# A graph-attention and transformer kernel: additive scores in 32 rows of the array, beside the attention's small products, and new orders on all engines

### Which function is being tuned?

```python
def gat_heads(x, adj, W, a):                      # W: [H,F,O], a: [H,2O]
    Wh = jnp.einsum('bnf,hfo->bhno', x, W)
    f1 = jnp.einsum('bhno,ho->bhn', Wh, a[:, :O])
    f2 = jnp.einsum('bhno,ho->bhn', Wh, a[:, O:])
    e = f1[:, :, :, None] + f2[:, :, None, :]     # the additive scores
    e = jnp.where(e > 0, e, 0.01 * e)
    e = jnp.where(adj[None, None] > 0, e, -1e9)
    return jnp.einsum('bhnm,bhmo->bhno', jax.nn.softmax(e, axis=-1), Wh)

def L0(x, adj):
    h = elu(gat_heads(x, adj, W_heads, a_heads))  # 4 heads of 256
    h = transpose(h, (0, 2, 1, 3)).reshape(B, N, -1)
    out = elu(gat_heads(h, adj, W_out[None], a_out[None])[:, 0])
    y = maximum(out @ w1 + b1, 0) @ w2 + b2 + out
    return layernorm(y) * ln_gamma + ln_beta

def L1(h, adj):                                   # 8 heads of 32
    q, k, v = (split_heads(h @ W.T + b) for W, b in ((Wq, bq), (Wk, bk), (Wv, bv)))
    scores = where(adj == 0, -inf, einsum('bhqd,bhkd->bhqk', q, k) / sqrt(32))
    return merge(einsum('bhqk,bhkd->bhqd', softmax(scores), v)) @ Wo.T + bo

x = layernorm(x + L0(x, adj))
x = layernorm(x + L1(x, adj))
```

### Which lines change?

- `LOW` goes from 32 to 16 and `HALF` from 64 to 32: the two halves of `add_scores` take rows 0 to 31 and 32 to 63 of the array. The masks of the low rows and the layout of the score weights follow.
- In TensorE's loop `add_scores` stands between `mha` and `qk_scores`; before it stood between two transposes. The order of the other products changes too: `k`, `q` and `x1_t` go from stage C to D, `gat_0` from B to A (they run at the end of one iteration instead of in the next), and both of the attention's transposes are in the iteration of their scores.
- The PSUM places are given out anew, and the orders on ScalarE, VectorE and GpSimd follow.
- At the start the split of the score weights and the first score rows come ahead of the splitting of `W_heads`.
- `warm` adds TensorE products whose results nobody reads: `ident` with `ident` into a PSUM place, one to eight of them at ten places near the start and in the end part. `keep_busy`, the same with `ones`, changes in two calls.

```diff
--- before.py
+++ after.py
@@ -59,72 +59,68 @@
 SLOPE = 0.01
 EPS = 1e-5
 LAGS = {"X": 0, "A": 1, "B": 2, "D": 3, "C": 4, "E": 5, "O": 6}
-LOW = 32
-HALF = 64
+LOW = 16
+HALF = 32
...
 PRODUCTS = [
-    ("qk_probs_t_0", "d0", "E", "qk_pt_ready_0"), ("add_scores_0", "b6", "A", "leaky_0"),
-    ("add_scores_1", "b5", "A", "leaky_1"), ("x1_t", "b4", "C", "x1_t_low"), ("h_t", "b7", "D", "h_t_ready"),
-    ("gat_0", "d0", "B", "gat_ready_0"), ("k", "b4", "C", "k_ready"), ("q", "d1", "C", "q_ready"),
-    ("ffn1", "b5", "D", "hid_high"), ("mha_t", "b7", "E", "mha_t_low"), ("qk_scores_0", "d0", "C", "qk_exp_0"),
-    ("qk_scores_1", "d1", "C", "qk_exp_1"), ("wh2_1", "b4", "B", "wh2_ready_1"),
-    ("wh2_0", "b6", "B", "wh2_ready_0"), ("v", "b4", "C", "v_ready"), ("f2_t", "b5", "B", "f2_t_ready"),
-    ("ffn2", "b6", "D", "y_ready"), ("add2_scores", "b4", "B", "add2_sum_f"), ("wh_0", "d0", "A", "wh_ready_0"),
-    ("p_t_0", "b7", "A", "p_t_ready_0"), ("p_t_1", "b6", "A", "p_t_ready_1"), ("wh_1", "d1", "A", "wh_ready_1"),
-    ("p2_t", "d0", "B", "p2_t_ready"), ("proj", "b7", "E", "y2_ready"), ("gat2", "b6", "B", "gat2_ready"),
-    ("qk_probs_t_1", "d0", "C", "qk_pt_ready_1"), ("f_t", "b7", "X", "f_t_low"),
-    ("gat_1", "d1", "A", "gat_ready_1"),
+    ("h_t", "d0", "D", "h_t_ready"), ("mha_t", "b5", "E", "mha_t_low"), ("add_scores_0", "b6", "A", "leaky_0"),
+    ("add_scores_1", "b4", "A", "leaky_1"), ("qk_scores_0", "d0", "C", "qk_exp_0"),
+    ("qk_scores_1", "d1", "C", "qk_exp_1"), ("wh2_1", "b7", "B", "wh2_ready_1"), ("ffn1", "b6", "D", "hid_high"),
+    ("wh2_0", "b4", "B", "wh2_ready_0"), ("wh_0", "d0", "A", "wh_ready_0"), ("f2_t", "b4", "B", "f2_t_ready"),
+    ("ffn2", "b5", "D", "y_ready"), ("wh_1", "d1", "A", "wh_ready_1"), ("add2_scores", "b7", "B", "add2_sum_f"),
+    ("qk_probs_t_0", "d0", "C", "qk_pt_ready_0"), ("p_t_0", "b5", "A", "p_t_ready_0"),
+    ("proj", "b6", "E", "y2_ready"), ("p_t_1", "b7", "A", "p_t_ready_1"),
+    ("qk_probs_t_1", "d1", "C", "qk_pt_ready_1"), ("v", "b5", "C", "v_ready"), ("p2_t", "b7", "B", "p2_t_ready"),
+    ("gat_0", "d0", "A", "gat_ready_0"), ("gat2", "b6", "B", "gat2_ready"), ("x1_t", "b7", "D", "x1_t_low"),
+    ("gat_1", "d1", "A", "gat_ready_1"), ("k", "b5", "D", "k_ready"), ("q", "b4", "D", "q_ready"),
+    ("f_t", "b7", "X", "f_t_low"),
 ]
 PLACE = {product: place for product, place, _, _ in PRODUCTS}
...
@@ -465,6 +461,12 @@
                 for _ in range(n):
                     pe.matmul(bank[place][:, 0:P], ones, ones, start=True, stop=True)
 
+            def warm(place, n):
+
+                pe.wait_ge(*held.get(place, (prepared["wf_steps"], 4)))
+                for _ in range(n):
+                    pe.matmul(bank[place][:, 0:P], ident[:], ident[:], start=True, stop=True)
+
             pe.wait_ge(prepared["pool_constants"], 7)
             keep_busy(10, "b4")
             for half in range(2):
@@ -476,7 +478,7 @@
                             mm = pe.matmul(bank["b7"][:, c:c + 2], stage_wt[:, h, oc, kc * P:(kc + 1) * P], a_cols[:, h, oc],
                                            start=(oc == 0), stop=(oc == KC - 1))
             mm.then_inc(prepared["head_scores"], 1)
-            keep_busy(2, "b4")
+            keep_busy(5, "b4")
 
             def split_product(dst, lhs, rhs):
 
@@ -771,36 +773,41 @@
 
             pe.wait_ge(prepared["wf_steps"], 6)
             f_product(group[0], None)
+            pe.wait_ge(dve_done["f_t_low"], 1)
+            keep_busy(3, "b6")
+            add_scores(group[0], None)
             out_scores(0)
-            keep_busy(3, "d0")
-            add_scores(group[0], None)
             pe.wait_ge(prepared["wh_low"], 2)
+            wh_product(0, group[0], None)
             wh_product(1, group[0], None)
-            wh_product(0, group[0], None)
             out_scores(1)
             pe.wait_ge(dve_done["add_norm"], 1)
             probs_transposed(0, group[0], None)
             probs_transposed(1, group[0], None)
             f_product(group[1], None)
             gat_product(0, group[0], None)
+            pe.wait_ge(act_done["f_t_high"], 2)
+            pe.wait_ge(dve_done["f_t_low"], 2)
+            add_scores(group[1], None)
...
             def body(g, it):
-                qk_probs_transposed(0, g["E"], it)
+                h_transposed(g["D"], it)
+                mha(g["E"], it)
                 pe.wait_ge(dve_done["f_t_low"], g["A"].plus(1).value())
                 add_scores(g["A"], it)
-                x1_transposed(g["C"], it)
-                h_transposed(g["D"], it)
-                gat_product(0, g["B"], it)
-                qk_product("k", wk_w, g["C"], it)
-                qk_product("q", wq_w, g["C"], it)
-                ffn1(g["D"], it)
-                mha(g["E"], it)
                 qk_scores(g["C"], it)
                 wh2_product(1, g["B"], it)
+                ffn1(g["D"], it)
                 wh2_product(0, g["B"], it)
-                v_product(g["C"], it)
+                wh_product(0, g["A"], it)
                 f2_transposed(g["B"], it)
                 ffn2(g["D"], it)
+                wh_product(1, g["A"], it)
                 add2_scores(g["B"], it)
-                wh_product(0, g["A"], it)
+                qk_probs_transposed(0, g["C"], it)
+                pe.wait_ge(dve_done["add_norm"], g["A"].plus(1).value())
                 probs_transposed(0, g["A"], it)
+                proj(g["E"], it)
                 probs_transposed(1, g["A"], it)
-                wh_product(1, g["A"], it)
+                qk_probs_transposed(1, g["C"], it)
+                v_product(g["C"], it)
                 add2_probs_transposed(g["B"], it)
-                proj(g["E"], it)
+                gat_product(0, g["A"], it)
                 gat2_product(g["B"], it)
-                qk_probs_transposed(1, g["C"], it)
+                x1_transposed(g["D"], it)
+                gat_product(1, g["A"], it)
+                qk_product("k", wk_w, g["D"], it)
+                qk_product("q", wq_w, g["D"], it)
                 f_product(g["X"], it)
-                gat_product(1, g["A"], it)
 
             loop(pe, body)
...
+            qk_product("q", wq_w, last[1], None)
             qk_product("k", wk_w, last[1], None)
-            qk_probs_transposed(0, last[2], None)
-            qk_product("q", wq_w, last[1], None)
-            qk_probs_transposed(1, last[2], None)
+            mha(last[2], None)
             qk_scores(last[1], None)
-            mha(last[2], None)
             v_product(last[1], None)
+            warm("b4", 4)
             x1_transposed(last[0], None)
+            warm("b6", 8)
+            qk_product("q", wq_w, last[0], None)
             qk_product("k", wk_w, last[0], None)
-            qk_product("q", wq_w, last[0], None)
+            qk_quarter_transposed(2, last[1], None)
             qk_quarter_transposed(0, last[1], None)
-            qk_quarter_transposed(2, last[1], None)
             qk_scores(last[0], None)
             qk_quarter_transposed(3, last[1], None)
             qk_quarter_transposed(1, last[1], None)
             proj(last[2], None)
+            v_product(last[0], None)
             pe.wait_ge(act_done["qk_pt_ready_0"], upto("qk_pt_ready_0", last[1], 1))
             mha(last[1], None)
-            v_product(last[0], None)
             qk_quarter_transposed(0, last[0], None)
+            warm("d1", 7)
             qk_quarter_transposed(2, last[0], None)
-            proj(last[1], None)
             qk_quarter_transposed(1, last[0], None)
             qk_quarter_transposed(3, last[0], None)
+            proj(last[1], None)
+            pe.wait_ge(act_done["qk_pt_ready_0"], upto("qk_pt_ready_0", last[0], 1))
             mha(last[0], None)
+            warm("b4", 7)
             proj_graph(0, last[0], None)
             proj_graph(1, last[0], None)
 
@@ -1284,361 +1302,362 @@
                 act.activation(small_w[i][1][0][:], small_stage(i), ACT.Copy).then_inc(prepared["small_high"], 1)
 
             x_high(group[0])
+            pick_copy()
+            f_copy(group[0])
             wh_w_high(0)
             wh_w_high(1)
-            pick_copy()
-            f_copy(group[0])
+            ones_copy()
+            slope(1, group[0])
             slope(0, group[0])
-            slope(1, group[0])
             wo_w_high()
+            add_exp(1, group[0])
             add_exp(0, group[0])
-            add_exp(1, group[0])
-            wh_copy(1, group[0])
...
             def body(g, it):
-                qk_probs_copy(0, g["E"])
+                out_rows(g["O"])
+                gat_exp(1, g["B"])
+                gat2_high(g["D"])
+                k_copy(g["C"])
+                q_copy(g["C"])
+                f_copy(g["A"])
+                h_copy(g["D"])
+                gat_high_0(g["B"])
+                slope(0, g["A"])
                 slope(1, g["A"])
-                x1_high(g["C"])
-                out_rows(g["O"])
-                gat2_high(g["D"])
```

(323 more changed lines are left out.)

944 lines of the change are left out of this document (422 added, 522 removed), and 86 rows, old and new, of the table OTHER_PLACES.

### What does the profiler show before the change?

The page is one execution under the profiler, slowest core; times in us unless marked ns, Lnnn a source line. Parts: engine busy times, 40 slices in busy tenths (PEclk is TensorE's granted clock), DMA queues, the critical chain, the costliest instruction groups (busy, mean ns, idle before and its releaser), DMA issues.

```text
span 1083.3 us, 27678 instructions
## 1 busy us (share of the span) xinstructions
PE 1055.8 (97%) x9622; PEld 985.4 (91%) x9622; DVE 935.1 (86%) x3494; ACT 888.9 (82%) x2735; POOL 331.1 (31%) x496
## 2 busy tenths in 40 slices
PE   7989999999999999999999999999999999999986
PEld 7879999999999999999999999999999999999975
DVE  3679888988898988899898899898889988988896
ACT  3768887988888888988888888888888888888686
POOL 0233253322332232333132333223233314332432
PEclk7999999999999999999999999999999999999998
DMA  9100001101000000000000100000000000100001
GB/s 284 40 1 21 21 2 31 41 20 31 29 29 29 29 0 29 29 29 29 29 10 19 29 29 29 29 29 0 29 29 29 29 29 0 31 2 21 21 11 40
DMA packets 28074, 32.46 MB, mean 30 GB/s; under 512 B 2756, under 2 KB 23496, under 8 KB 27896
## 3 DMA queue, kind: packets, MB, share of 16 engines
q1 hardware_dynamic: 27344, 31.47, 9.4%
q10 hardware_dynamic: 680, 0.34, 0.1%
HBM read 23.41 MB, written 8.39 MB: 29 GB/s over the span
## 4 chain that ended last, share of the span: by engine, by line
PE 90%; DVE 4%; ACT 2%; POOL 1%; issue 1%; DMA 1%; SPq 0%; POOLq 0%; DVEq 0%
PE b L495 23%; PE d L486 16%; PE b L502 11%; PE d L668 10%; PE d L626 5%; PE b L486 4%; PE d L537 3%; PE b L723 3%; PE d L495 3%; PE b L742 2%; PE b L616 2%; PE b L679 2%; PE d L502 1%; PE b L515 1%; PE b L586 1%
## 5 line engine op out<-in xcount | busy, mean ns | idle before, releaser
L1139 ACT ACTIVATE qk_p<-d,qk_max 128x128 f32<-128x128 f32 x480 | 168.4, 393 | 3.1 <-DVE qk_max L1923 3.1
L1662 POOL TENSOR_TENSOR vare<-mv,eps 128x2 f32<-128x2 f32 x96 | 21.9, 228 | 408.6 <-DVE mv L1894 408.5
L1923 DVE CUSTOM_DVE_ANT_0 d<-d,mask 128x128 f32<-128x128 f32 x480 | 122.0, 328 | 24.7 <-issue 24.7
L1710 POOL TENSOR_TENSOR gat_gp_low<-gat_g,gat_gp_high 128x1024 fp32r<-128x1024 f32 x32 | 77.2, 2411 | 202.9 <-ACT gat_gp_high L1229 202.9
L495 PE MATMUL b<-wo_w_high,gat_gp_high 128*128 128x258 f32 x504 | 127.0, 289 | 0.0
L668 PE MATMUL d<-add_pt,wh 128*128 128x128 f32 x1024 | 124.7, 275 | 0.4 <-ACT add_pt L1179 0.4
L495 PE MATMUL b<-wo_w_low,gat_gp_high 128*128 128x258 f32 x504 | 123.7, 283 | 0.0
L668 PEld LDWEIGHTS d<-add_pt,wh 128*128 128x128 f32 x1024 | 119.5, 192 | 0.8 <-issue 0.5
L1139 ACT ACTIVATION_READ_ACCUMULATOR qk_p<-d,qk_max 128x1 f32 x480 | 112.4, 234 | 0.0
L486 PE MATMUL d<-wh_w_high,x_t_high 128*128 128x512 f32 x256 | 104.0, 406 | 0.0
L486 PE MATMUL d<-wh_w_high,x_t_low 128*128 128x512 f32 x256 | 101.2, 395 | 0.0
(11 more groups left out here) (274 smaller groups left out, 3419.5 us busy)
## 6 DMA issues: line engine op xcount, KB each, us to landing
x_in<-in_xT SPq DMA_DIRECT2D x32, 256.0 KB, 3.1
x_res<-in_x SPq DMA_DIRECT2D x32, 256.0 KB, 3.2
out_x<-out_s SPq DMA_DIRECT2D x31, 256.0 KB, 2.2
gat_g<-in_W_headsT SPq DMA_DIRECT2D x2, 512.0 KB, 4.8
wh<-in_W_heads SPq DMA_DIRECT2D x2, 512.0 KB, 9.2
qk_p<-in_W_outT SPq DMA_DIRECT2D x1, 1024.0 KB, 11.1
shared<-in_W_out SPq DMA_DIRECT2D x1, 1024.0 KB, 13.4
qk_pt<-in_w SPq DMA_DIRECT2D x2, 256.0 KB, 10.9
```

What stands on the lines that cost most here:

```text
L1139: a = act.activation(qk_p[:, r, ob, b, :], at(f"qk_scores_{half}", g)[:, j * P:(j + 1) * P], ACT.Exp, bias=mx[:, j:j + 1], scale=-1.0, acc ...
L1710: pool.tensor_tensor(flat(gat_gp[1][:, 0], "k n"), gat_g[:, 0, :], flat(gat_gp[0][:, 0], "k n").bitcast(F32), ALU.subtract).then_inc(pool_ ...
L1923: d = dve.tensor_tensor_reduce(out=s, in0=s, in1=mask4[:, 0, :], scale=-1.0, scalar=3e38, op0=ALU.add, op1=ALU.min, accum_out=mx[:, j:j + 1])
```

### What were the times without the change?

| | |
|---|---|
| time, median of 3 | 1085.28 us (1085.23 to 1085.67) |
| the profiled execution's time | 1085.11 us |
| its span in the profile | 1083.3 us |
| TensorE matmul busy | 1055.8 us (97%), 9622 instructions |
| TensorE weight loads busy | 985.4 us (91%) |
| VectorE busy | 935.1 us (86%) |
| ScalarE busy | 888.9 us (82%) |
| GpSimd busy | 331.1 us (31%) |
| mean granted TensorE clock | 0.987 |

### Did it help?

Run time went up by 1.8%.

| | before | after |
|---|---|---|
| time, median | 1085.26 us (1085.12 to 1085.67, 4 runs) | 1104.92 us (1101.23 to 1106.25, 4 runs) |
| ratio | | 1.0175 (95%: 1.0148 to 1.0203) |
| span of the profiled execution | 1083.3 us | 1104.7 us |
| TensorE busy | 1055.8 us (97%) | 1062.2 us (96%) |
| VectorE busy | 935.1 us (86%) | 978.7 us (89%) |

VectorE runs the same number of instructions and is busy 43.6 us longer. The prediction was 1073.5 us.

What follows compares the result with a forecast made beforehand. The prediction took TensorE's own stream and its waits at the two ends to bound the kernel. From 1085.3 us it took 9.5 for the loop and 2.5 for reordering and earlier score weights, giving 1073.3; predicted 1073.5, range 1064 to 1084.

Steps and rivals of the forecast that it cites:

- TensorE sets the pace: Steady loop: TensorE busy 31.88 to 31.99 of a group's 32.0 us; only its own stream or end waits move time.
- The additive scores between the attention's small products: Loop: scores cut to 32 rows between those products save 0.3 us per group, times 32 about 9.5 us.
- Reordering at the ends: Start and end of the kernel: reordering and earlier score weights save 2.5 us; fillers keep the clock but shorten no chain.
- The strongest way to the other side: Loop: little work before the additive scores, x1's transposes close behind ffn2; waits of 0.4 us per group; slower 0.10.
- The price of 1088 us: Whole kernel: about 1088 us if a wait of 0.4 us or more per group uses up the saving.
- The sum, 1073.3 us: Whole kernel: 1085.3 us less 9.5 in the loop and 2.5 for reordering and earlier score weights.

### Why was the prediction wrong?

**The main cause of the measured time.** VectorE and GpSimd get in each other's way in every group of the loop. Both subtract with both inputs in SBUF: VectorE 512 elements (`gat2_low`, of the second attention layer's output), GpSimd 1024 (`gat_low_0`, of the first layer's). In the new order GpSimd becomes ready just as VectorE goes from one subtraction to the next. GpSimd began 0.05 us earlier, and VectorE's instruction took 2.88 us instead of 0.69. Behind it in VectorE's order stand `leaky`, which reads the additive scores, and the maxima of the attention scores; both free PSUM places for later products. TensorE waited 1.19 us for such a place in each of 22 groups, and a group took 33.10 us where it had taken 32.05. With one more wait, which lets GpSimd begin only after VectorE's subtraction, the changed kernel took 1071.5 us instead of 1104.9. With VectorE's two subtractions exchanged and nothing else, it took 1071.4 us. In both a group took 31.65 us.

The Trainium skill, "SBUF — State Buffer", section "Who interferes with whom", says that a VectorE instruction with two SBUF inputs contends with a GpSimd instruction that reads SBUF, and that the one that comes second is blocked until the first is done. Both traces agree with that: VectorE's subtraction ended 0.54 us after GpSimd's when it came second, and when it came first GpSimd's record grew from 2.39 to 2.99 us. The section also says that a VectorE instruction with at most one SBUF input doesn't contend outside the two-port modes; beside GpSimd's subtraction, `leaky` (one input in PSUM) took its usual 0.68 us.

**The step that failed.** The prediction put waits inside the loop at nothing: it said that only TensorE's own stream and its waits at the two ends move the time, and it priced VectorE's instructions at their usual length in the new order. The runs showed instead 1.45 us a group, 31.9 us in 22 groups, from one VectorE instruction that was held for 2.2 us.

Point by point:

- *TensorE sets the pace, so only its own stream and its waits at the ends count.* Right for the kernel before (busy 31.88 to 31.99 of 32 us) and again for the changed kernel without the collision (31.64 of 31.64). Wrong for the changed kernel, where the pace runs through VectorE in each group.
- *The additive scores between the attention's small products save 0.3 us a group, 0.2 to 0.4.* Right in size. The scores and the two small products took 2.57 us in the new order, where 2.12 and at least 0.74 were taken, 0.29 less. With the collision taken away a group took 31.65 us against 32.05, 0.40 less, which holds the rest of the new order too. The 32 rows are worth nothing by themselves: put into the kernel before they gave 1084.8 us beside 1084.6. At the new place they are worth 0.22 us a group by the traces (with 64 rows there and the collision taken away the kernel took 1074.9 us and a group 31.87). The other 0.18 us comes from the place and the orders together; no run separates them.
- *Reordering at the ends saves 2.5 us.* Neither shown nor refuted. Outside the twenty groups compared the span was 442.3 us before and 442.7 in the changed kernel; with the collision taken away it was 439.6, 435.1 and 435.5 us in three kernels whose groups take 31.65 us. Much of this spread arises at the very start: in the executions with 442.7 and 439.6 us 32 small products near 6 us took 6.83 us, in the one with 435.1 they took 3.73. The rests hold a dozen groups each, so they don't separate the ends from the loop's gain either. The fillers had no gain that could be shown: with GpSimd's subtraction put later the kernel took 1068.8 us without them and 1071.5 us with them, and the intervals of the ratios to the kernel before overlap (0.983 to 0.9877 and 0.9856 to 0.9923).
- *The strongest way to the other side was a wait for the score rows or for the transposes of x1, of 0.4 us a group or more.* This looked for waits along the data's own chain. The weight load ahead of the additive scores did wait for the score rows, 0.2 us a group, without idle time of TensorE's products there. The wait that cost was on another chain, a place in PSUM that came free late, and its origin was an instruction four times as long as usual. Slower had a chance of 0.10. The price of 1088 us doesn't follow from the sum either: 32 times 0.4 us on top of 1073.3 is 1086.1.
- *The sum, 1073.3 us.* The changed kernel without the collision took 1071.5 us. That is close in part by luck: a group saved 0.40 us where 0.3 was put in, and what the ends saved isn't known. The missing term was 1.45 us a group, 32 us in all.

The profiled executions of the changed kernel and of the one with GpSimd's subtraction put later began alike (6.83 us for those 32 products) and took 1106.25 and 1074.08 us. Their difference, 32.2 us, agrees with the 31.9 us of 22 groups; the medians differ by 33.4 us.

The profile before held the sign. `gat2_low` took 684 ns in the median and 2845 ns once, and it was the releaser of TensorE's wait of 2.1 us, the second longest of its waits:

```profile
PE d L502 <- DVE gat_gp_low L1914: 2.1, 1, 2.1
```

VectorE's instruction and GpSimd's stood like this there:

```profile
61.88 2.85 DVE L1914 TENSOR_TENSOR gat_gp_low<-shared,gat_gp_high 128x512 fp32r<-128x512 f32 x1
```

```profile
61.40 2.77 POOL L1710 TENSOR_TENSOR gat_gp_low<-gat_g,gat_gp_high 128x1024 fp32r<-128x1024 f32 x1 [2.85 <-ACT gat_gp_high L1229]
```

In the loop of the kernel before the same GpSimd instruction ran from 605.23 to 607.62 us, beside score maxima that read PSUM, and these took their usual 0.33 us. A change that gives VectorE a new order puts another instruction beside it, and the maximum of one line gives the price of a bad one.

Moving the instruction that is waited for, while the stall stays, did not help: with `leaky` of the second half moved ahead of the maxima the kernel took 1116.5 us, as TensorE then waited 1.6 us a group at two other products.

### What carries over to other kernels?

When a change reorders VectorE, look at what GpSimd runs in that moment: a VectorE subtraction with both inputs in SBUF should not come up behind a long one of GpSimd if a product hangs on it, and the cure can be free, an exchange of two neighbours or a wait on the engine that has time. An instruction whose maximum is far above its median (684 and 2845 ns here) can be a wait in disguise: it counts as busy time, so no list of waits shows it on its own engine. A busy time that rises at an equal count of instructions (935 to 979 us here) is the same sign.

### What did the runs show of the hardware?

- The additive scores took 0.74 us between products of full height whether cut to 64 or to 32 rows. Between the attention's value products (cut to 32 columns) and its score products (cut to 32 rows), they and the score products together took 1.77 us in 64 rows and 1.55 us in 32 rows, and in 32 rows the first score products of the attention started before the last of the additive scores (613.54 and 613.64 us). The Trainium skill, "TensorEngine Tiling (Array Packing)", section "Key Properties", says that a change of tiling mode drains the engine. The numbers agree with that: 32 rows saved time beside a neighbour of the same cut, and none without one.
- An instruction held by the other engine is recorded as running from the moment it is ready. VectorE's shows 2.88 us for 0.69 us of work, GpSimd's 2.99 for 2.39.
- The start differs between executions of kernels whose start is the same. The 32 small products near 6 us took 6.83 us in the profiled execution of the changed kernel and 3.73 in that of the kernel with the two subtractions exchanged. The clock column doesn't show it: it says 1.00 for the first 20 us of the execution with 6.83 and 0.82 for the other.
